# Queries and keys of a chunk by one matmul each, laid out through a DRAM image and GpSimd copies

## Chip, core and metric

One NeuronCore of a Trainium2 chip runs the whole program; the other cores idle. The metric is the device time of one execution in microseconds. A profiled execution gives a trace of every instruction of TensorE, VectorE, ScalarE, GpSimd and of the DMA issues of SyncE (SP); its times are one execution's own.

## What is computed

Thirty-two batches of 256 tokens by 128 channels go through an adaptive layer norm, windowed attention with 16 heads of 8 channels, a residual, a second adaptive norm, and a mixture of 8 experts (top 2) with a residual. All in float32. The part that the change touches is how queries and keys come to be:

```python
h = _layernorm(x) * (1 + ca) + sa
q = (x @ Wq.T + bq).reshape(b, H, s, D)      # x here is h; D = 8, H = 16
k = (x @ Wk.T + bk).reshape(b, H, s, D)
mask = (j >= i - W_SIZE) & (j < i + W_SIZE)
scores = jnp.where(mask, einsum('bhid,bhjd->bhij', q, k), 0.0) * scale
out = einsum('bhij,bhjd->bhid', softmax(scores), v)
```

The reshape takes the 256 x 128 block of a batch in memory order, so a head is 16 consecutive tokens with all their channels: row r of head position i = 16 r + c holds channels 8c to 8c+7 of token 16 h + r.

## The kernel before

The attention part works on 16 **chunks** of two batches (512 tokens, `CT`). A chunk has 8 **groups** (`CG`) of 4 heads (`HG`). Groups run in a software pipeline, one per **slot**: `slot(it, g)` is written out once per engine, and every engine has its own order of statements in it. `over_groups` (L69) writes 16 slots out, loops over bodies of 16 slots (two chunks), writes the last body out and then 15 slots of tail. In slot G, TensorE makes the scores of group G (L1386, four heads, with an added mask term L1389), the row-shifted queries of group G-1 (L1434, L1437), the shifted transposed scores of G-2 (L1398), and weighs the values of G-3 (L1419). VectorE takes row maxima (L1010) and writes the shift (L1071), ScalarE copies `q_shift` (L1237) and takes exponentials (L1232), GpSimd clears the masked triangles (L668, L670), copies the shift into `e_arg` (L660) and does the residual work of finished batches (L694 to L733, by slot modulo 4) and the scatters to the experts' rows (L684).

TensorE multiplies in single-pass float32 ("fp32r") here, so queries and keys are split in a rounded high part and the rest. The 128 partitions of `q_pack` and `k_pack` are 4 heads x a slot of 32 rows: three times 8 channels (high and low parts in an order that makes high x high + low x high + high x low), and a row `SHIFT` = 24 that carries a one or the shift.

During the slots of chunk T the next chunk T+1 is **prepared** (`prep`):

- slot 0: `tokens` (L1329) transposes the normalised tokens, ScalarE's `modulate` (L1188) writes `hT`, `values` (L1336) projects the values, VectorE adds the bias; SP stores them (`store_v`) and later loads them in head layout (`load_v`, L466: two DMAs into `v_slot`, in pieces of 8 channels). `load_v` stands in slot 4 of SP's order and waits until the old contents have been used: by the weighing matmuls and by the mask matmul (`s_mk`, L1492, last of the old chunk's in slot 3).
- keys in slots 1 to 4, queries in slots 2, 3, 5 and 6 (`KEY_SLOTS`, `QUERY_SLOTS`): `project` (L1343) makes a quarter of the 16 columns c: a bias matmul (L1351) and 16 small matmuls (L1356) of 32 output rows each, with weights `w_slot` that repeat each head's 8 columns three times. ScalarE's `round_piece` (L1196) writes the rounded copy, VectorE's `pack` (L817) writes high or low parts into `k_pack` or `q_pack` with a strided output (L830).
- SP's `spread_k` (L477), in slot 5: four DMAs of 256 KB copy `k_pack` into the block-diagonal `k_diag`. The first scores of the next chunk wait for them (`s_kd`) and for all query pieces (`s_q`).

SP issues in the order of its slots, and a wait there holds all that follows. In the first chunks SP also issues eight `late_load`s (experts' weights and padding rows) in slots 6 to 13. A setup ahead of slot 0 loads weights, makes the modulation, prepares the bias operands (L950 to L978) and prepares chunk 0.

Of the kernel before, what the change touches and what calls it, by code (L numbers as in the profile page):

```python
# [5 lines left out]
P = 128  # L6
F32 = mybir.dt.float32
# [8 lines left out]
H, D = 16, 8  # L16
# [13 lines left out]
CQ = C // 4  # L30
# [19 lines left out]
POOL_SETUP = 35  # L50

KEY_SLOTS, QUERY_SLOTS = (1, 2, 3, 4), (2, 3, 5, 6)
FIN = 4

DVE_SILU, DVE_WEIGHTS, DVE_MOD, DVE_COLUMNS, DVE_BIAS, DVE_ROWS, DVE_LATE = 3, 13, 15, 19, 48, 54, 56
# [64 lines left out]
def build(nc, x, wq, bq, wk, bk, wv, bv, w_gate, w1, b1, w2, b2, cond, wmod, out):  # L120
    with ExitStack() as ctx:
# [18 lines left out]
        x_mid = dram("x_mid", [NB, S, E])  # L140

# [20 lines left out]
        low_mask = sb("low_mask", [P, 2])  # L162
        quad = sb("quad", [P, 1])
        bias_ind = sb("bias_ind", [P, 4, P], BF16)


        w_slot = sb("w_slot", [P, 2, C, SLOT])
        wvT = sb("wvT", [P, E])
        experts = sb("experts", [P, NE, EXP])
        bias_lhs = sb("bias_lhs", [P, 2, CQ, P], BF16)  # L170
# [14 lines left out]
        rounded = sb("rounded", [P, 2, 4, P], F32R)  # L185
# [6 lines left out]
        with ExitStack() as setup:  # L192
            w_nat = passing(setup, "w_nat", [P, 3, E])

            bias_row = passing(setup, "bias_row", [3 * 4, 2, CQ, D])
            bias_rest = passing(setup, "bias_rest", [3 * 4, 2, CQ, D])
            bias_part = passing(setup, "bias_part", [3 * 4, 3, 2, CQ, D], BF16)
            bias_mine = passing(setup, "bias_mine", [3 * 4, 3, 2, CQ, D], BF16)
            part_row = passing(setup, "part_row", [P, 3])
            bias_bits = passing(setup, "bias_bits", [P, 1], I32)  # L200
# [104 lines left out]
        s_bias = sem("s_bias")  # L305
# [10 lines left out]
        s_rq = sem("s_rq")  # L316
        s_rk = sem("s_rk")
# [83 lines left out]
        NLD = 6  # L401
# [37 lines left out]
        def _(sp):  # L439
            for n, w in enumerate((wk, wq, wv)):  # L440
                sp.dma_start(w_nat[:, n, :], w).then_inc(s_ld, 16)
            sp.dma_start(bv_all[:, :], bv.rearrange("(o e) -> o e", o=1).to_broadcast([P, E])).then_inc(s_ld, 16)
# [11 lines left out]
            for n, b in enumerate((bk, bq)):  # L454
                for a in range(3):
                    sp.dma_start(bias_row[4 * a:4 * a + 4, n, :, :],
                                 b.rearrange("(q c d) -> c q d", c=4, d=D)).then_inc(s_bias, 16)
# [18 lines left out]

            def spread_k(u, par):  # L477
                apart(sp, s_k, CQ * (u + 1))
# [9 lines left out]
            load_v(0, 0)  # L488
            sp.wait_ge(s_pool0, 6)
# [16 lines left out]
            def slot(it, g):  # L506
# [6 lines left out]
                if s == 1 and live(T + 1, CHUNKS) and live(T, CHUNKS):  # L513
                    store_v(T + 1)
# [1067 lines left out]
```

## Time and profile before

| | |
|---|---|
| median of 3 runs | 1300.9 us (1299.66 to 1304.05) |
| the profiled execution | 1304.94 us; its span 1303.2 us |
| mean granted TensorE clock | 0.94 |
| first scores | 61.6 us |
| slots 0 to 127 | 61.6 to about 907 us |
| busy: TensorE, VectorE, ScalarE, GpSimd | 83%, 71%, 55%, 52% |
| hardware DMA queue | 79.1 MB, 28.6% of 16 engines |

The page gives shares of the whole span; it mixes setup, attention and experts. To read one chunk, the trace is cut at the matmul L1434, which stands once in every slot a short way behind its first scores; that start is called the slot's **mark** below. TensorE's columns name a line, the tiles and how many instructions were merged; a float32 matmul shows as two instructions. "idle before" names what ended an engine's wait. The clock column is the granted share of 2.4 GHz. In the issue table of the page, a `k_diag` DMA has 256 KB and a `late_load` 130, 256, 256 and 64 KB.

### The profile page before, as it was taken

The page shows a single profiled execution, that of the slowest core. Times are in us where ns is not written, and L with a number is a line of the kernel's source. Part 1 is how long each engine was busy: PE and PEld are TensorE (multiplying, and loading weights), DVE is VectorE, ACT ScalarE, POOL GpSimd, SP SyncE. Part 2 cuts the span into 40 slices and gives each one's busy share as a digit, 9 for nine tenths or more (in the row PEclk, how much of TensorE's full clock was granted, in tenths as well). Part 3 has the DMA queues.
Part 4 walks back from the last instruction along what each step waited for, and adds up shares of the span by engine and source line. Part 5 has one row for each costly group of instructions (what it writes and reads, how often), then busy time and mean ns, then how long its engine had stood idle before and what let it go on. Part 6 is the DMA issues. An engine that isn't in the chain of part 4 may idle for free. (4 is left out here: it accounts for less than half of the span.)

```text
span 1303.2 us, 38798 instructions
## 1 busy us (share of the span) xinstructions
PE 1084.8 (83%) x11911; PEld 882.2 (68%) x12034; DVE 926.3 (71%) x3058; ACT 714.4 (55%) x1779; POOL 676.1 (52%) x1027
## 2 busy tenths in 40 slices
PE   1599999989979979997998999998359999999930
PEld 0477677766767767676776777766249888888820
DVE  6677888968869877896987889777444555555546
ACT  0256666656656656665665666666225555555510
POOL 7013455546545564554564655667724544554543
PEclk9899999989989999998998999999569999999975
DMA  1337433313324132241422423220162222222258
GB/s 37 53 56 200 81 62 78 69 42 64 65 53 87 46 65 49 69 87 41 69 48 58 79 60 69 41 74 28 41 182 70 75 73 79 73 77 73 63 156 253
DMA packets 268804, 99.17 MB, mean 76 GB/s; under 512 B 142720, under 2 KB 263112, under 8 KB 268648
## 3 DMA queue, kind: packets, MB, share of 16 engines
q1 hardware_dynamic: 259944, 79.11, 28.6%
q0 software_dynamic: 8704, 17.97, 4.0%
q8 instruction: 99, 1.62, 0.5%
q14 instruction: 57, 0.47, 0.1%
HBM read 48.55 MB, written 31.70 MB: 62 GB/s over the span
## 5 line engine op out<-in xcount | busy, mean ns | idle before, releaser
L668 POOL TENSOR_SCALAR_AFFINE_SELECT probs<-probs 128x512 f32<-128x512 f32 x128 | 81.4, 636 | 314.0 <-ACT probs L1232 313.9
L746 POOL DMA_INDIRECT y_token<-y_out,dest x144 | 143.8, 999 | 160.2 <-DVE row_gate L1156 80.3
L1010 DVE TENSOR_REDUCE row_max<-pS1b 128x2 f32<-128x512 f32 x256 | 174.4, 681 | 59.6 <-PE pS1b L1389 57.3
L1010 DVE TENSOR_REDUCE row_max<-pS1a 128x2 f32<-128x512 f32 x256 | 175.3, 685 | 48.2 <-PE pS1a L1389 44.9
L1232 ACT ACTIVATE probs<-pS2b 128x512 f32<-128x512 f32 x256 | 154.2, 602 | 81.8 <-PE pS2b L1398 81.6
L1386 PE MATMUL pS1a<-k_diag,q_pack 128*128 128x256 f32 x512 | 130.0, 334 | 40.1 <-issue 27.6
L1232 ACT ACTIVATE probs<-pS2a 128x512 f32<-128x512 f32 x256 | 154.4, 603 | 2.7 <-PE pS2a L1398 2.0
L1551 PEld LDWEIGHTS pO<-w_ring,hidT 128*128 128x128 f32 x1152 | 138.3, 193 | 20.5 <-issue 17.8
L1551 PE MATMUL pO<-w_ring,hidT 128*128 128x128 f32 x1152 | 143.1, 278 | 9.4 <-DVE y_sum L1172 9.3
L684 POOL DMA_INDIRECT x_expert<-h_rows,row_i x128 | 130.0, 1016 | 34.6 <-issue 34.6
L1419 PE MATMUL pO<-probs,v_slot 128*32 128x256 f32 x2048 | 138.7, 389 | 0.0
L1398 PE MATMUL pS2b<-q_shift,k_diag 128*128 128x256 f32 x512 | 125.5, 327 | 1.0 <-ACT probs L1232 0.8
L1386 PEld LDWEIGHTS pS1a<-k_diag,q_pack 128*128 128x128 f32 x512 | 79.4, 195 | 67.2 <-issue 37.8
L1398 PE MATMUL pS2a<-q_shift,k_diag 128*128 128x256 f32 x512 | 122.6, 321 | 0.0
L1306 ACT ACTIVATE y_out<-y_sum,row_gate 128x128 f32<-128x128 f32 x144 | 50.0, 394 | 127.8 <-DVE y_sum L1172 127.8
L1386 PE MATMUL pS1b<-k_diag,q_pack 128*128 128x256 f32 x512 | 117.4, 311 | 1.1 <-DVE row_max L1010 1.0
L1237 ACT ACTIVATE q_shift<-pB 128x256 fp32r<-128x256 f32 x128 | 49.2, 385 | 121.4 <-PE pB L1437 120.1
L1386 PEld LDWEIGHTS pS1b<-k_diag,q_pack 128*128 128x128 f32 x512 | 79.5, 193 | 42.0 <-issue 36.7
L1139 DVE COPY w_ring<-experts 128x1156 f32 x72 | 55.9, 777 | 52.8 <-issue 39.0
L1419 PEld LDWEIGHTS pO<-probs,v_slot 128*32 128x32 f32 x2048 | 56.4, 110 | 37.4 <-issue 4.1
L1398 PEld LDWEIGHTS pS2b<-q_shift,k_diag 128*128 128x128 f32 x512 | 80.2, 197 | 1.8 <-ACT probs L1232 1.8
L670 POOL TENSOR_SCALAR_AFFINE_SELECT probs<-probs 128x512 f32<-128x512 f32 x128 | 81.3, 635 | 0.0
(234 smaller groups left out, 2583.7 us busy)
## 6 DMA issues: line engine op xcount, KB each, us to landing
k_diag<-k_pack SPq DMA_DIRECT2D x64, 256.0 KB
xs<-x_expert SPq DMA_DIRECT2D x72, 130.0 KB, 2.2
fin_y<-y_token SPq DMA_DIRECT2D x32, 256.0 KB, 4.0
x_in<-in_L_attn_x_dram SPq DMA_DIRECT2D x16, 256.0 KB, 3.2
v_rows<-xn SPq DMA_DIRECT2D x16, 256.0 KB, 2.3
v_slot<-v_rows SPq DMA_DIRECT2D x32, 128.0 KB, 6.5
x_res<-in_L_attn_x_dram SPq DMA_DIRECT2D x32, 128.0 KB
experts<-in_L_ffn_W_dram SPq DMA_DIRECT2D x16, 256.0 KB, 4.6
```

Of the source, the lines that this page charges most:

```text
L668: pool.affine_select(out=pr[:, :, P:2 * P], in_=pr[:, :, P:2 * P], compare_op=ALU.is_ge, fill=0.0, base=0, pattern=[[0, HG], [-1, P]], cha ...
L670: pool.affine_select(out=pr[:, :, 2 * P:3 * P], in_=pr[:, :, 2 * P:3 * P], compare_op=ALU.is_ge, fill=0.0, base=-1, pattern=[[0, HG], [1, P]],
L684: pool.indirect_dma_start(x_expert[:, :], bass.IndirectOffsetOnAxis(ap=row_i[:, b, k, e:e + 1], axis=0), h2_rows[:, b, e, k, :], None).the ...
L746: pool.indirect_dma_start(y_token[:, :], bass.IndirectOffsetOnAxis(ap=dest[:, (u - 1) % SU, k:k + 1], axis=0), y_out[:, (u - 1) % 2, k, :] ...
L1010: dve.tensor_reduce(row_max[:, g % 2, h, :], pS1[h % 2][:, :].rearrange("p (k j) -> p k j", k=NBLK), AX_X, ALU.max).then_inc(s_red, 1)
L1139: dve.tensor_copy(w_ring[:, r, :], experts[:, bass.ds(e, 1), :].rearrange("p o n -> p (o n)")).then_inc(s_w, 1)
L1232: act.activation(probs[:, g % 2, h, :], pS2[h % 2][:, :], ACT.Exp).then_inc(s_exp, 1)
L1306: act.activation(y_out[:, q, k, :], y_sum[:, q, k, :], ACT.Copy, scale=row_gate[:, (u - 1) % SU, k:k + 1]).then_inc(s_yout, 1)
L1386: pe.matmul(pS1[h % 2][:, k * S:(k + 1) * S], q_pack[:, par, s, k * P:(k + 1) * P], k_diag[:, par, s, h, :], start=True, stop=False, skip_ ...
L1398: last = pe.matmul(pS2[h % 2][:, k * S:(k + 1) * S], k_diag[:, g2 // CG, g2 % CG, h, k * P:(k + 1) * P], q_shift[:, g % 2, :], start=True, ...
L1419: last = pe.matmul(pO[SLOT * h:SLOT * h + SLOT, 0:S], v_slot[:, g3 // CG, k, g3 % CG, h, :], probs[:, (g - 3) % 2, h, k * S:(k + 1) * S], ...
L1551: last = pe.matmul(pO[:, k * E:(k + 1) * E], hidT[:, q, c, k * P:(k + 1) * P], w, start=(c == 0), stop=(c == HC - 1))
```

## The change

For each chunk, `project(u, n)` is now one plain float32 matmul for keys and one for queries, both in slot 1: weights `w_dc` with output rows in the order (channel, c), 512 columns in the order (head, group, r). ScalarE writes `high` (rounded, with the bias), VectorE writes `low` as the remainder, over `hT`. SP writes three parts of 256 KB of them into a DRAM tensor `images[n]` whose rows are those of the head slots; the constant row was written once in the setup. It reads the image back (1 MB) into `stage`, one tile for keys and queries in turn, and GpSimd copies it in 4 pieces of 512 elements a partition, reading with a step of 128 elements, into `k_pack` or `q_pack`. The bias matmuls and all their setup go. `spread_k` moves from slot 5 to slot 6, behind the read of the query image. The weighing matmuls stand ahead of the last scores in slots 0 and 1 only (before: 0, 2, 3, 5, 6). The first score matmul of a bank alone carries `start`. The scores wait for query pieces two groups at a time.

```diff
@@ sync
+            for n in range(2):
+                sp.wait_ge(s_const, n + 1)
+                sp.dma_start(images[1 - n], (q_pack[:, 0, :, :], stage[:, :, :, :])[n].bitcast(F32)).then_inc(s_img[1 - n], 16)
...
+            def write_image(u, n):
+                apart(sp, s_hi[n], u + 1)
+                apart(sp, s_lo[n], u + 1)
+                apart(sp, s_img[n], 16 + 16 * PARTS * u)
+                apart(sp, s_stage[n], 16 * u)
+                for part in range(PARTS):
+                    piece = low if part == 1 + n else high
+                    sp.dma_start(images[n].rearrange("(h s) i -> h (s i)", h=HG)[:, part * D * S * CG:(part + 1) * D * S * CG]
+                                 .rearrange("h (p i) -> p h i", p=P),
+                                 piece[:, :, :, :].bitcast(F32).rearrange("p h g r -> p h (g r)")).then_inc(s_img[n], 16)
+
+            def read_image(u, n):
+                apart(sp, s_img[n], 16 + 16 * PARTS * (u + 1))
+                if n == 1:
+                    apart(sp, s_k, PIECES * (u + 1))
+                else:
+                    apart(sp, s_q, PIECES * u)
+                sp.dma_start(stage[:, :, :, :].bitcast(F32).rearrange("p c g r -> p (c g r)"), images[n]).then_inc(s_stage[n], 16)
...
+                if s == 3 and live(T + 1, CHUNKS) and live(T, CHUNKS):
+                    write_image(T + 1, 0)
                 if s == 4 and live(T + 1, CHUNKS) and live(T, CHUNKS):
                     load_v(T + 1, 1 - par)
-                if s == KEY_SLOTS[-1] + 1 and live(T + 1, CHUNKS) and live(T, CHUNKS):
+                    read_image(T + 1, 0)
+                    write_image(T + 1, 1)
+                if s == 5 and live(T + 1, CHUNKS) and live(T, CHUNKS):
+                    read_image(T + 1, 1)
+                if s == 6 and live(T + 1, CHUNKS) and live(T, CHUNKS):
                     spread_k(T + 1, 1 - par)
@@ gpsimd
+            def unpack(u, n, i, par):
+                apart(pool, s_stage[n], 16 * (u + 1))
+                if i == 0:
+                    if n == 0:
+                        apart(pool, s_kd, 16 * HG * u)
+                    else:
+                        apart(pool, s_qs, CG * (u - 1))
+                dst = k_pack if n == 0 else q_pack[:, par, :, :]
+                pool.tensor_copy(dst[:, GP * i:GP * i + GP, :].rearrange("p g (r c) -> p g r c", r=R),
+                                 stage[:, :, GP * i:GP * i + GP, :].rearrange("p c g r -> p g r c")).then_inc(s_q if n else s_k, 1)
...
+                if s in (4, 5, 6, 7) and live(T + 1, CHUNKS) and live(T, CHUNKS):
+                    for i in range(PIECES // 2):
+                        unpack(T + 1, s // 6, PIECES // 2 * (s % 2) + i, 1 - par)
@@ vector
+            dve.wait_ge(s_const, 1)
+            dve.tensor_scalar(stage[:, :, :, :].rearrange("p c g r -> p (c g r)"),
+                              q_pack[:, 0, :, :].bitcast(F32).rearrange("p g i -> p (g i)"),
+                              shift_row[:, 0:1], None, ALU.add).then_inc(s_const, 1)
...
+            def remainder(u, n):
+                dve.wait_ge(s_hi[n], u + 1)
                 if n == 0:
...
+                    dve.wait_ge(s_pB, 2 * u + 2)
                 else:
...
+                    dve.wait_ge(s_img[0], 16 + 16 * PARTS * (u + 1))
...
+                dve.scalar_tensor_tensor(out=low.rearrange("p h g r -> p (h g r)"), in0=pP[n][:, :],
+                                         scalar=bias_dc[:, n:n + 1],
+                                         in1=high[:, :, :, :].bitcast(F32).rearrange("p h g r -> p (h g r)"),
+                                         op0=ALU.add, op1=ALU.subtract).then_inc(s_lo[n], 1)
...
+                if prep and s == 2:
+                    remainder(T + 1, 0)
+                if prep and s == 4:
+                    remainder(T + 1, 1)
@@ scalar
+            def round_high(u, n):
+                act.wait_ge(s_pB if n else s_pA, 2 * u + 2)
+                if n == 1:
+                    act.wait_ge(s_img[0], 16 + 16 * PARTS * (u + 1))
+                    act.wait_ge(s_lo[0], u + 1)
...
+                act.activation(high[:, :, :, :].rearrange("p h g r -> p (h g r)"), pP[n][:, :], ACT.Identity,
+                               bias=bias_dc[:, n:n + 1]).then_inc(s_hi[n], 1)
...
+                if prep and s == 1:
+                    round_high(T + 1, 0)
+                if prep and s == 3:
+                    round_high(T + 1, 1)
@@ tensor
-                pe.matmul(pP[n][:, :], bias_lhs[:, n, i, :], bias_ind[:, :, :].rearrange("p c n -> p (c n)"),
-                          start=True, stop=False, skip_group_check=True)
-                heads = hT[:, :].rearrange("p (g h r) -> p h g r", h=HG, r=R)
-                for c in range(4):
-                    for h in range(HG):
-                        last = pe.matmul(pP[n][SLOT * h:SLOT * h + SLOT, c * P:(c + 1) * P].rearrange("p (g r) -> p g r", r=R),
-                                         w_slot[:, n, 4 * i + c, :], heads[:, h], start=False, stop=(c == 3),
-                                         skip_group_check=True)
-                last.then_inc(s_pB if n else s_pA, 1)
+                pe.matmul(pP[n][:, :].rearrange("p (h g r) -> p h g r", h=HG, r=R), w_dc[:, n, :],
+                          hT[:, :].rearrange("p (g h r) -> p h g r", h=HG, r=R), start=True, stop=True).then_inc(s_pB if n else s_pA, 1)
...
-                if s in QUERY_SLOTS or s == 0:
+                if s < 2:
                     weigh_values()
...
-                if s not in QUERY_SLOTS and s != 0:
+                if s >= 2:
                     weigh_values()
```

## Rows read from the trace of the kernel before

**Rows 1.** Page, engines: busy us (share of span), instructions

```profile
PE 1084.8 (83%) x11911; PEld 882.2 (68%) x12034; DVE 926.3 (71%) x3058; ACT 714.4 (55%) x1779; POOL 676.1 (52%) x1027
```

**Rows 2.** Stretches by engine: us, busy (instructions), TensorE clock, DMA share, GB/s

```profile
715.98:767.89 51.91, 48.39 (x628) 38.13 (x636) 44.38 (x149) 34.61 (x84) 30.72 (x53) 1.00 0.33 65
767.89:819.40 51.51, 48.25 (x629) 38.13 (x636) 44.30 (x149) 34.46 (x84) 30.82 (x53) 1.00 0.34 66
819.40:869.82 50.42, 46.65 (x617) 36.84 (x623) 41.20 (x128) 31.98 (x78) 30.50 (x53) 1.00 0.31 62
813.89:819.40 5.51, 5.50 (x53) 4.58 (x54) 3.34 (x9) 3.87 (x9) 3.45 (x8) 1.00 0.01 3
869.82:907.13 37.31, 34.13 (x314) 25.97 (x315) 30.13 (x111) 24.32 (x63) 26.58 (x44) 1.00 0.13 40
216.83:275.23 58.40, 50.37 (x629) 40.03 (x636) 44.39 (x149) 34.84 (x84) 30.70 (x53) 0.94 0.29 60
```

**Rows 3.** Groups, VectorE: operation, count | busy us, mean ns | idle before

```profile
L830 DVE SCALAR_TENSOR_TENSOR k_pack<-rounded,low_mask,pPa 128x512 fp32r<-128x512 f32 x64 | 71.9, 1124 | 3.6 <-ACT rounded L1198 3.1
```

**Rows 4.** TensorE in time, a preparing chunk: start us, us, line, tiles

```profile
766.72 1.05 PE L1340 MATMUL pPb<-wvT,hT 128*128 128x128 f32 x8
767.53 0.48 PE L1386 MATMUL pS1a<-k_diag,q_pack 128*128 128x256 f32 x2
...
768.26 0.46 PE L1398 MATMUL pS2a<-q_shift,k_diag 128*128 128x256 f32 x2
768.56 0.40 PE L1386 MATMUL pS1b<-k_diag,q_pack 128*128 128x256 f32 x2
...
769.87 0.48 PE L1398 MATMUL pS2a<-q_shift,k_diag 128*128 128x256 f32 x2
...
771.53 0.51 PE L1386 MATMUL pS1b<-k_diag,q_pack 128*128 128x256 f32 x2
...
780.87 0.36 PE L1434 MATMUL pB<-q_pack,ident_r 128*128 128x256 f32 x1
...
783.17 0.69 PE L1492 MATMUL pB<-v_slot,tri 128*128 128x144 f32 x4
```

**Rows 5.** DMA issues of SP's queue in that chunk: start us, us

```profile
784.13 4.13 SPq L474 DMA_DIRECT2D v_slot<-v_rows  x2
```

**Rows 6.** Stretches of 2 us in that chunk: the last two columns are DMA

```profile
790.00:792.00 2.00, 1.84 (x39) 1.50 (x38) 1.48 (x3) 1.82 (x5) 1.72 (x3) 1.00 0.77 46
792.00:794.00 2.00, 2.00 (x25) 1.18 (x24) 1.97 (x5) 1.40 (x3) 1.53 (x6) 1.00 0.10 6
798.00:800.00 2.00, 1.84 (x40) 1.49 (x40) 1.90 (x10) 1.29 (x4) 0.80 (x2) 1.00 0.92 206
```

**Rows 7.** Stretch of 10 us in the last part of the kernel

```profile
1270.00:1280.00 10.00, 0.00 (x0) 0.00 (x0) 7.92 (x10) 0.00 (x0) 4.15 (x3) 0.50 1.06 300
```

**Rows 8.** Groups, GpSimd

```profile
L668 POOL TENSOR_SCALAR_AFFINE_SELECT probs<-probs 128x512 f32<-128x512 f32 x128 | 81.4, 636 | 314.0 <-ACT probs L1232 313.9
...
L660 POOL TENSOR_SCALAR e_arg<-nshift 128x8 f32<-128x8 f32 x128 | 32.3, 253 | 51.9 <-DVE nshift L1071 48.8 <-issue 1.4
...
L729 POOL TENSOR_TENSOR h2f<-h2f,ga_all 128x256 f32<-128x256 f32 x32 | 23.4, 731 | 5.7 <-POOL h2f L724 3.4
...
L425 POOL TENSOR_TENSOR fin_y<-fin_y 128x512 f32<-128x512 f32 x4 | 5.8, 1455 | 28.5 <-DMA fin_y<-y_token 28.5
```

**Rows 9.** Setup in time: VectorE, SP's queue, TensorE

```profile
7.50 12.90 DVE L773 TENSOR_SCALAR c_exp<-c_exp 128x128 f32<-128x128 f32 x1 [7.38 <-ACT c_exp L1186]
...
38.81 0.41 SPq L463 DMA_DIRECT2D v_rows<-xn  x1
41.15 3.78 SPq L474 DMA_DIRECT2D v_slot<-v_rows  x2
53.50 4.01 SPq L482 DMA_DIRECT2D k_diag<-k_pack  x4
...
61.59 0.77 PE L1386 MATMUL pS1a<-k_diag,q_pack 128*128 128x256 f32 x2 [7.76 <-DMA k_diag<-k_pack]
```

More of the change, by code:

```diff
@@ L184, in build @@
         hT = sb("hT", [P, CT])
-        rounded = sb("rounded", [P, 2, 4, P], F32R)
+        high = sb("high", [P, HG, CG, R], F32R)
+        low = hT[:, :].bitcast(F32R).rearrange("p (h g r) -> p h g r", h=HG, g=CG)
+        stage = sb("stage", [P, C, CG, R], F32R)
         v_tok = xn
@@ L963, in _ @@
-            step(dve.tensor_copy(bias_part[:, 2, :, :, :], bias_rest[:, :, :, :]))
-            step(dve.tensor_scalar(bias_mine[:, 0, :, :, :], bias_part[:, 0, :, :, :], part_row[0:12, 0:1], None, ALU.mult))
-            for part in range(1, 3):
-                step(dve.scalar_tensor_tensor(out=bias_mine[:, part, :, :, :], in0=bias_part[:, part, :, :, :],
-                                              scalar=part_row[0:12, part:part + 1], in1=bias_mine[:, part - 1, :, :, :],
-                                              op0=ALU.mult, op1=ALU.add))
@@ L969, in _ @@
-            for n in range(2):
-                for part in range(3):
-                    dst = bias_lhs[0:12, n, :, :].rearrange("r q (h m) -> r q h m", h=HG)[:, :, :, part * D:(part + 1) * D]
-                    free_step(dve.tensor_copy(dst, bias_mine[:, 2, n, :, :].unsqueeze(2).broadcast_to([12, CQ, HG, D])))
-            free_step(dve.memset(bias_lhs[0:4, 0, :, :].rearrange("r q (h m) -> r (q h) m", h=HG)[:, :, SHIFT:SHIFT + 1], 1.0))
-            step(dve.tensor_scalar(row_bits[:, :], row_id[:, :], 3, None, ALU.bitwise_and))
@@ L976, in _ @@
-            step(dve.tensor_copy(quad[:, :], row_bits[:, :]))
-            for c in range(4):
-                free_step(dve.tensor_scalar(bias_ind[:, c, :], quad[:, 0:1].broadcast_to([P, P]), float(c), None, ALU.is_equal))
             assert dve0[0] == DVE_BIAS, dve0[0]
             values(0)
+            for n in range(2):
+                remainder(0, n)
             layer_terms(1, 1, 0)
-            for i in range(CQ):
-                pack(0, 0, i, 0)
-                pack(0, 1, i, 0)
             dve.wait_ge(s_dve0, DVE_BIAS)
@@ L1188, in modulate @@
             def modulate(u):
-                act.wait_ge(s_pA, (CQ + 1) * u + 1)
-                after(act, s_pB, (CQ + 1) * u)
+                act.wait_ge(s_pA, 2 * u + 1)
+                after(act, s_pB, 2 * u)
+                if not isinstance(u, int) or u > 0:
+                    act.wait_ge(s_img[1], 16 + 16 * PARTS * u)
                 for b in range(CB):
@@ L1211, in _ @@
             modulate(0)
-            for i in range(CQ):
-                round_piece(0, 0, i)
-                round_piece(0, 1, i)
+            for n in range(2):
+                round_high(0, n)
             normalise(1, 1)
```

144 lines of the change are left out of this document (57 added, 87 removed).

## The prediction, made before the changed kernel ran

> **What bounds the kernel now.** I read the engine table of the page first, then stretches of the trace cut at a fixed mark in each group (the matmul at L1434), then single engines in order of time. The span has a setup to 61.6 us, an attention part of 16 chunks of 8 groups to about 920 us, and an expert part that the change leaves alone. TensorE is the busiest engine [rows 1], and in a chunk that also prepares the next one it works 48 of 51.9 us with VectorE at 44 and GpSimd at 31 [rows 2]. The last chunk prepares nothing: its slots 1 to 7 take 37.3 us, where the same slots of a preparing chunk take 46.0 (51.51 less the 5.51 of slot 0) [rows 2]. So preparing costs about 8.7 us a chunk, and TensorE's order sets it. A chunk that ends at the turn of the loop over two chunks takes 58.4 us, because TensorE waits about 4.4 us for instructions and its clock then falls (mean 0.94) [rows 2]; there are five of those, six of about 51.9, and chunks 13 and 14 of 51.5 and 50.4 [rows 2]. What must be asked of the change is whether transfers stay out of it.
>
> **Removed.** Each of the eight projection pieces of a chunk stretches TensorE's order from 0.30 us (the start of the scores' L1398 to the next L1386, no piece between) to 1.66 us (with one) [rows 4]: 1.36 us each, 10.9 us a chunk. VectorE loses eight packs of 1.1 us [rows 3], ScalarE eight rounding copies; both lie beside TensorE's work and give the end nothing by themselves.
>
> **Added on the three compute engines.** Two matmuls of 512 columns: the values' four of 128 columns take 0.81 us together [rows 4], so 0.85 us each, 1.7 us a chunk, on the path. Two ScalarE copies and two VectorE remainders (at most 1.1 us, like the pack [rows 3]) replace eight of each, beside other work. From slot 2 on, the weighing matmuls move behind the last scores, which covers the wait for the shift row: I take 5.0 us a slot instead of the last chunk's 5.33 (37.31/7). TensorE alone would thus need 5.5 + 7 x 5.0 + 1.7 = 42.2 us a chunk. If nothing else came late, that is a gain of 9 to 10 us a chunk. I don't believe it, for the next reason.
>
> **The new loop through the transfers.** I count from the mark of slot 0: marks at 0, 5.5, 12.2, 17.2, then every 5.0 us.
> (a) The high and low parts of the keys are done in slot 2, and their image (768 KB) is written by about 20. That write is not late.
> (b) SP's queue then holds the two v_slot loads, which wait for the mask matmul (L1492) of slot 3. Today they are issued 3.3 us behind that slot's mark [rows 4, 5], in the new order at 20.5. They take 4.1 us of issue, and their small pieces keep the rings busy for 8.2 us, until 792.3 in the stretch shown [rows 5, 6]. The read of the key image (1 MB) is issued behind them, so its data start at 28.7. At 300 GB/s, the best rate in the trace for HBM rows [rows 7], it needs 3.5 us, plus 0.6 to land: 32.8.
> (c) GpSimd reaches the first key copies at about 28.5 and stands there until 32.8. Then follow two copies, three operations on h2f and x_new of at most 0.73 (2.1 us, 0.3 of gaps), e_arg 0.25, two selects at 0.636, two more copies [rows 8]: 32.8 + 3.9 + 4c, c being one copy.
> (d) Only then may SP read the query image into the same stage tile, and only behind it come x_res, ga_all, x_mid (320 KB) and the four spreads of slot 6, which must have landed before the first scores of the next chunk. Start and landing 2.0 us, read 3.5, small transfers 1.6, and 1 MB of spread at the 206 GB/s of today's [rows 6] 5.2: 12.3 us. A lone spread takes 8.1 us today from issue to first use [rows 9], so 12.3 for twice the bytes and more is no pessimist's figure.
> The chunk is the sum: 49.0 + 4c.
> **c is not in the trace**: no long GpSimd row reads with a step. From below, the select over 512 elements, one input, 0.64 us; from above, a two-input operation over 512 elements on GpSimd, 1.46 us [rows 8]. The copy has one input like the first but steps 512 bytes a read, so I take about the middle, 1.0. A gain is excluded, since the copy moves as many elements as the select. Chunk: 53.0 us (51.6 to 54.8).
>
> The Trainium skill (GPSIMD Engine Reference, Performance pitfalls for Q7 kernels) says that a read whose step exceeds 8 bytes costs about 2.9 instead of 1.9 cycles an element, 1.24 us for 512 at 1.2 GHz. No row here shows it; by it the chunk would be 54.0, inside the range above. The Trainium skill (DMA: Bandwidth & Descriptors, Anatomy of one DMA) put a DMA at 2.0 us plus its bytes over 436 GB/s; the trace's best is 300 [rows 7], and with the page's rate two reads would give back 2 us.
>
> **Other stalls in that loop.** VectorE's statistics of x_new in slot 5 stand ahead of the last maximum of the slot, and x_new now comes at 37.2 instead of about 30. The shift row follows at 38.7, TensorE's slot 6 waits for it from 32.2, and six idle microseconds may drop its clock, as the stop at the loop's turn does today (mean 0.94 in that chunk [rows 2]). That gives marks of about 38.8, 45.3 and 50.3: just under 53.0, so it costs nothing while the spread is later, and is the next bound behind it. At the turn of the loop it ends 4.4 later and cold: 57.2 against 58.4 today.
>
> **Setup.** VectorE's first operation with a fast SBUF mode stood 12.9 us until GpSimd's memsets had ended [rows 9]. The new fill of the stage tile (2048 elements) will stand there too, and memsets of about 1.3 us more come before: all behind it starts 2.4 us later, with what the smaller weight copies save taken off. From there: values stored 41.2 (38.81 today), v_slot loads issued 43.5, rings busy to 51.7, key image written 54.9 (768 KB at 300 GB/s and 0.6), read 60.4, four copies 64.4, then query read and spread 10.7 (12.3 without the small transfers): 75.1 against 61.6 [rows 9], +13.5 us. The removed bias preparation (4.5 us of VectorE) lay ahead of all this, but the v_slot loads now bound it; its gain is in the sum already.
>
> **Sum.** Setup +13.5. Chunks 0 and 1 carry the eight late loads (706 KB each, 2.4 us at 300 GB/s), now ahead of the spreads and between the images: +3 and +7. Chunks 2, 4 to 12 (even), 13 and 14: 8 x 53.0 less (6 x 51.9 + 51.5 + 50.4) = +11. Five turning chunks: -6. The last chunk, weighing moved: -2. Together +26.5 to +27. The profiled execution was 1304.94 us, 4 us above the median 1300.9; I add to the median: 1328 us.
>
> **Rivals.** (1) *The transfers stay hidden.* If the image read runs between the small v_slot pieces rather than behind them, it lands 5.5 us behind its own issue at 24.6, at 30.1, and the chunk is 50.3 with c = 1.0, 48.9 with 0.64; with reads overlapping the spread, 47. For it speaks that the DMA share under the v_slot loads is only 0.77 [rows 6], against it that all come from one queue. Around 3 us off 13 chunks: 1328 - 38 = 1290; at the far end 1265. This is the faster side; it decides once the loop of (b) to (d) falls under 51.5. (2) *The image reads run at the spread's rate*, 206 GB/s instead of 300: +1.7 us for each read, 3.4 a chunk, and +3.4 in the setup. 13 x 3.4 + 4 = +48: 1376. For it: scatters, stores and spreads share the rings here, and the 300 were measured with idle engines. (3) *In between*, the loop and TensorE's saving cancel, setup included: 1297 to 1305. (4) The change doesn't relieve TensorE, because the two wide matmuls wait for each other: nothing in the rows speaks for it, 1 in 100, counted with (2).
>
> **Chances.** Forecast (1305 to 1350) 0.42, rival 2 (above 1350) 0.25, rival 1 (below 1297) 0.25, in between 0.08. Within 0.3% is 1297 to 1305, about what a measurement of this kernel tells from no change. Faster 0.25, same 0.08, slower 0.67. The range leaves out the far end of rival 1 and that of rival 2: 1278 to 1388.
>
> **What would show it.** In the profile after: GpSimd idle before its first key copy of a chunk on the stage read, 3 to 5 us; TensorE idle at the first scores of a chunk on k_diag<-k_pack, where it has none in today's chunks; VectorE idle before the x_new statistics of slot 5; a chunk from mark to mark of 53 us; the first scores at about 75 us; a copy near 1.0 us. The forecast falls if the chunks measure under 51.5, or if the key copies find their tile ready.

## Result: 1404 us against 1302, and the profile after

The changed kernel takes 1404.1 us (median of 4 runs, 1395.4 to 1409.9), the kernel before 1302.5 beside it: ratio 1.078, 95% interval 1.072 to 1.084. Forecast: 1328, range 1278 to 1388. The sign is right, the size missed by 76 us.

The page after, its engines and clock:

```profile
span 1403.1 us, 30883 instructions
PE 1027.4 (73%) x7875; PEld 822.9 (59%) x7875; DVE 880.8 (63%) x2933; ACT 671.8 (48%) x1683; POOL 808.5 (58%) x1155
PEclk9678898978989898897888889888957999999975
```

TensorE has lost 57 us of work against [rows 1], less than the 9.2 us of every preparing chunk would give, in part because more of the rest runs at the low clock: mean 0.866 over the span, 0.940 before. Added up over the clock's stretches in the two traces, TensorE is busy 170 us at 1.2 GHz, 55 before. At 2.4 GHz this work would take half the time, so by estimate the low clock adds 85 us to its busy time, where it added 27 before. The waits of the whole trace name the chain (engine, line, what it waited for: total, times, longest):

```profile
PE pB L1452 <- DVE nshift L1093: 162.8, 41, 10.6
DVE stats L890 <- POOL x_new L782: 139.9, 32, 8.9
POOL k_pack L689 <- DMA stage<-images: 105.1, 16, 31.9
PE pS1a L1404 <- DMA k_diag<-k_pack: 42.9, 3, 31.4
```

GpSimd stands for the key image (31.9 of the 105.1 us in the setup), VectorE's statistics stand for x_new, TensorE for the shift row. The wait for the spread keys, which the forecast made the bound, is the setup's 31.4 and two more, 11.5 us together. A slot's mark is now the matmul L1452, the same one as L1434 before. Chunk 13 is a plain chunk, one that does not end at the turn of the loop; its windows from mark to mark, slots 0 to 7, against the 51.51 of [rows 2]:

```profile
core 0: us, PE busy (x) PEld busy (x) DVE busy (x) ACT busy (x) POOL busy (x), PEclk, DMA share, GB/s
846.58:852.16 5.58, 5.58 (x53) 4.63 (x53) 4.85 (x9) 4.52 (x11) 5.02 (x8) 1.00 0.01 3
852.16:859.37 7.21, 6.36 (x49) 4.17 (x47) 4.33 (x9) 4.31 (x11) 5.78 (x12) 1.00 0.20 58
859.37:866.47 7.10, 5.15 (x46) 3.85 (x46) 6.04 (x24) 3.17 (x8) 4.62 (x6) 1.00 0.73 209
866.47:871.87 5.40, 5.31 (x50) 4.12 (x51) 4.79 (x23) 4.03 (x10) 2.02 (x4) 1.00 0.17 36
871.87:876.16 4.29, 4.29 (x41) 3.35 (x42) 3.95 (x10) 3.50 (x9) 3.60 (x7) 1.00 0.59 36
876.16:890.87 14.71, 4.91 (x46) 3.62 (x45) 6.43 (x21) 3.89 (x11) 9.05 (x14) 0.74 0.54 131
890.87:898.18 7.31, 7.31 (x45) 6.18 (x46) 6.03 (x30) 3.14 (x7) 2.87 (x4) 0.60 0.83 249
898.18:904.40 6.22, 5.61 (x54) 4.11 (x52) 5.89 (x22) 5.23 (x15) 5.73 (x9) 1.00 0.87 166
```

Slot 5 is the loss: 14.7 us with 4.9 of TensorE in it, then a slot 6 that TensorE fills, but at the low clock (mean 0.60). The four engines in order of time there (SP's queue, GpSimd, VectorE, TensorE), where [rows 5] and [rows 4] showed the queue and TensorE before:

```profile
869.73 3.77 SPq L475 DMA_DIRECT2D v_slot<-v_rows  x2
873.77 3.23 SPq L495 DMA_DIRECT2D stage<-images  x1
...
890.87 0.33 SPq L495 DMA_DIRECT2D stage<-images  x1
```

```profile
883.09 2.02 POOL L689 CAST k_pack<-stage 128x512 fp32r<-128x512 f32 x2 [5.29 <-DMA stage<-images]
...
886.70 0.72 POOL L782 TENSOR_TENSOR x_new<-h2f,x_res 128x256 f32<-128x256 f32 x1
...
888.76 2.03 POOL L689 CAST k_pack<-stage 128x512 fp32r<-128x512 f32 x2
```

```profile
887.45 0.49 DVE L890 BATCH_NORM_STATS2 stats<-x_new 128x6 f32<-128x128 f32 x2 [8.06 <-POOL x_new L782]
887.86 0.38 DVE L101 TENSOR_TENSOR r_tmp<-rstd 128x4 f32<-128x4 f32 x1
888.27 0.55 DVE L103 SCALAR_TENSOR_TENSOR r_tmp<-r_tmp,half_var 128x4 f32<-128x4 f32 x1
888.86 0.96 DVE L105 SCALAR_TENSOR_TENSOR rstd<-r_tmp,rstd 128x4 f32<-128x4 f32 x1
```

```profile
890.87 0.58 PE L1452 MATMUL pB<-q_pack,ident_r 128*128 128x256 f32 x1 [9.69 <-DVE nshift L1093]
```

The read of the key image is issued behind the v_slot loads and lands 9.1 us later; GpSimd, which has stood 5.3 us for it, starts at 883.09, x_new follows at 887.4, and VectorE, after 8.1 us of waiting, needs 3.4 more until the shift row is there. Of these, three small operations (L101 to L105) take 2.0 us; behind the mark, from 891.24, the same three take 0.5.

### The profile page after: what moved, and what is told of

It reads as the page before. It is cut to its first block and busy times, and to the rows that moved or that the text cites. A ratio compares the mean times of both kernels' runs of the same rounds, so it can differ in the third digit from the quotient of the medians.

```text
span 1403.1 us, 30883 instructions
## 1 busy us (share of the span) xinstructions
PE 1027.4 (73%) x7875; PEld 822.9 (59%) x7875; DVE 880.8 (63%) x2933; ACT 671.8 (48%) x1683; POOL 808.5 (58%) x1155
## 3 DMA queue, kind: packets, MB, share of 16 engines
q8 instruction: 66, 1.08, 0.3%
## 5 line engine op out<-in xcount | busy, mean ns | idle before, releaser
L714 POOL TENSOR_SCALAR_AFFINE_SELECT probs<-probs 128x512 f32<-128x512 f32 x128 | 82.2, 642 | 189.0 <-ACT probs L1258 188.9
L1404 PE MATMUL pS1a<-k_diag,q_pack 128*128 128x256 f32 x512 | 139.7, 356 | 64.0 <-DMA k_diag<-k_pack 42.9
L1452 PE MATMUL pB<-q_pack,ident_r 128*128 128x256 f32 x128 | 52.2, 408 | 167.3 <-DVE nshift L1093 162.8
L1404 PEld LDWEIGHTS pS1a<-k_diag,q_pack 128*128 128x128 f32 x512 | 86.0, 208 | 111.6 <-issue 80.9
L1416 PE MATMUL pS2b<-q_shift,k_diag 128*128 128x256 f32 x512 | 136.2, 350 | 1.4
L1416 PE MATMUL pS2a<-q_shift,k_diag 128*128 128x256 f32 x512 | 134.1, 347 | 0.0
L1452 PEld LDWEIGHTS pB<-q_pack,ident_r 128*128 128x128 f32 x128 | 26.8, 210 | 179.4 <-DVE nshift L1093 171.8
L689 POOL CAST k_pack<-stage 128x512 fp32r<-128x512 f32 x64 | 65.5, 1051 | 105.1 <-DMA stage<-images 105.1
L890 DVE BATCH_NORM_STATS2 stats<-x_new 128x6 f32<-128x128 f32 x64 | 15.6, 285 | 139.9 <-POOL x_new L782 139.9
L1404 PEld LDWEIGHTS pS1b<-k_diag,q_pack 128*128 128x128 f32 x512 | 89.2, 214 | 20.7 <-issue 12.3
```

The costliest lines, as they stand in the source:

```text
L689: pool.tensor_copy(dst[:, GP * i:GP * i + GP, :].rearrange("p g (r c) -> p g r c", r=R), stage[:, :, GP * i:GP * i + GP, :].rearrange("p c ...
L714: pool.affine_select(out=pr[:, :, P:2 * P], in_=pr[:, :, P:2 * P], compare_op=ALU.is_ge, fill=0.0, base=0, pattern=[[0, HG], [-1, P]], cha ...
L1404: pe.matmul(pS1[h % 2][:, k * S:(k + 1) * S], q_pack[:, par, s, k * P:(k + 1) * P], k_diag[:, par, s, h, :], start=(k == 0), stop=False, s ...
L1416: last = pe.matmul(pS2[h % 2][:, k * S:(k + 1) * S], k_diag[:, g2 // CG, g2 % CG, h, k * P:(k + 1) * P], q_shift[:, g % 2, :], start=True, ...
L1452: pe.matmul(pB[:, 0:S], ident_r[:, :], q_pack[:, g1 // CG, g1 % CG, :], start=True, stop=False, skip_group_check=True)
```

## The experiments

Each is an edit of the changed kernel ("after"). The runs of the kernel before beside them had medians of 1299.3 to 1301.6 us; ratios are to these, with their 95% intervals.

**First four: which link of the chain costs.** The statistics of x_new behind the shift row, in VectorE's slot:

```diff
-                if j == 1 and live(B - 2, NB):
-                    batch_stats(B - 2, b)
...
                 if j == 1 and live(B - 2, NB):
+                    batch_stats(B - 2, b)
                     batch_mean(B - 2)
```

> Edit on the changed kernel: VectorE's statistics of x_new go behind the slot's fourth maximum and the shift row, where they stood between the third and the fourth maximum. Theory A (the chunk is set in slot 5: the statistics wait for x_new, the shift row waits behind them, TensorE idles 9.7 us and restarts at the low clock): the idle of 9.7 us at L1452 goes, TensorE stays warm, and the next things that come late are GpSimd's e_arg and selects of slot 5 (887.4 and 888.8 in chunk 13) and then the key spread; a plain chunk of about 55.5 us instead of 57.9, in all about 1370 us. Rival B (the spread of the keys at the end of the transfers sets the chunk, as the prediction had it, and the stall in slot 5 only fills time that would be spent waiting anyway): chunk 57 to 58, 1395 to 1405 us, the idle moves to the first scores of a chunk on k_diag. Rival C (nothing but the stall is late): chunk about 48 to 50, 1290 us.

The copies last in GpSimd's slots (the `if s in (4, 5, 6, 7)` block of unpack moved to the end of the slot):

> Edit on the changed kernel: GpSimd's copies from the stage tile stand last in their slots (4 to 7), behind x_new and the h2 operations, where they stood ahead of them. Theory A: x_new comes at about 879.5 instead of 887.4 in the count of chunk 13, the stall in slot 5 goes; GpSimd still stands until the stage tile has landed (about 883), so e_arg and the selects of slot 5 end at 886.5 instead of 888.8, the query read and the spread come 2 us earlier; TensorE then waits for k_diag at the first scores of a chunk: chunk about 54 us, in all about 1350 us. Rival B (the spread sets the chunk already): 1375 to 1395, only the 2 us by which the spread is earlier. Rival D (what costs is GpSimd's copies beside VectorE, wherever they stand): 1395 to 1405.

The key image read ahead of the v_slot loads:

```diff
                 if s == 4 and live(T + 1, CHUNKS) and live(T, CHUNKS):
-                    load_v(T + 1, 1 - par)
                     read_image(T + 1, 0)
+                    load_v(T + 1, 1 - par)
                     write_image(T + 1, 1)
```

> Edit on the changed kernel: SP issues the read of the key image ahead of the two v_slot loads, where it stood behind them. Theory A (the read waits behind the v_slot loads in the queue, GpSimd stands for it, x_new is late): the stage tile lands at about 875.5 instead of 883 in the count of chunk 13, GpSimd no longer stands, x_new comes at 882; TensorE's wait in slot 5 falls from 9.7 to about 3 us with the clock kept, and the spread lands some 5 us earlier: chunk about 52 us, in all about 1320 us. Rival E (the read's own time is what is long, the queue in front of it not): GpSimd still stands 3 us or more, chunk 56 to 57, 1385 us or more.

> The three edits together (statistics behind the shift row, stage copies last in their slots, key image read ahead of the v_slot loads). Theory A: no stall is left inside slots 4 to 7; the bound is then the chain key copies, query read, spread, which TensorE meets at the first scores of a chunk on k_diag: chunk about 51 us, in all about 1310 us. If nothing else came late (rival C): chunk 45 to 47, about 1260 us. If contention of GpSimd's copies with VectorE sets the pace (rival D): 1340 us or more.

| edit | us | ratio to before |
|---|---|---|
| statistics behind the shift row | 1389.0 | 1.070 (1.065 to 1.075) |
| copies last in the slot | 1395.8 | 1.071 (1.066 to 1.076) |
| image read ahead | 1334.9 | 1.026 (1.022 to 1.031) |
| all three | 1346.2 | 1.037 (1.033 to 1.040) |

The queue order alone is worth 69 us of the 101.6: theory A of that run (52 us a chunk, 1320 us) against rival E, though the gain came out smaller (a plain chunk of 53.3 us, 1334.9). With it the read is issued at slot 3, GpSimd finds its tile ready (no wait in the row) and VectorE's 8.1 us fall to 1.1; the kernel with the read ahead:

```profile
816.91 2.12 POOL L689 CAST k_pack<-stage 128x512 fp32r<-128x512 f32 x2
```

```profile
821.38 0.48 DVE L890 BATCH_NORM_STATS2 stats<-x_new 128x6 f32<-128x128 f32 x2 [1.13 <-POOL x_new L782]
```

```profile
824.80 0.58 PE L1452 MATMUL pB<-q_pack,ident_r 128*128 128x256 f32 x1 [3.86 <-DVE nshift L1093]
```

Moving the statistics gained only 15 us, and its interval overlaps that of the changed kernel (1.072 to 1.084). It is neither theory A's 1370 nor rival B's 1395 to 1405: the wait changed its place. TensorE now stands for VectorE's maxima a little later, and then for the spread, which was close behind all along (in chunk 13 of the changed kernel it lands 1.4 us ahead of the end of the chunk):

```profile
882.78 0.80 PE L1403 MATMUL pS1a<-k_diag,q_pack 128*128 128x256 f32 x2 [8.73 <-DVE row_max L1030]
...
893.72 0.50 PE L1403 MATMUL pS1a<-k_diag,q_pack 128*128 128x256 f32 x2 [0.99 <-DMA k_diag<-k_pack]
```

The 8.73 us were not expected. x_new, and with it VectorE's statistics, is late wherever they stand, and what stands behind them moves with them: here the first maximum of slot 6, of which TensorE needs the bank. The copies put last gained 8 us, which is inside the noise, and not theory A's 50; that is rival D's range, and the upper edge of rival B's. x_new came early, but TensorE then waited 6.3 and 3.1 us for k_diag at the first scores behind chunks 12 and 13. All three together were 11 us worse than the read alone, clear of noise. Theory A (1310) and rival C (1260) miss; rival D had 1340 or more. Rows of that kernel show what rival D named, a single small operation of VectorE that stands until two copies in a row have ended; how much of the 11 us that is, no run tells.

```profile
834.36 1.93 DVE L859 SCALAR_TENSOR_TENSOR mean_off<-mean_var,rstd 128x4 f32<-128x4 f32 x1
...
842.68 2.36 DVE L101 TENSOR_TENSOR r_tmp<-rstd 128x2 f32<-128x2 f32 x1
```

**Second four: what the copies cost once the queue is mended.** All on the kernel with the read ahead (1334.9). The copies on ScalarE:

```diff
+            def unpack_act(u, n, i, par):
...
+                act.copy(dst[:, GP * i:GP * i + GP, :].rearrange("p g (r c) -> p g r c", r=R),
+                         stage[:, :, GP * i:GP * i + GP, :].rearrange("p c g r -> p g r c")).then_inc(s_q if n else s_k, 1)
```

> On top of the kernel with the key image read ahead of the v_slot loads (1334.9 us, plain chunk 53.5): the eight copies of a chunk out of the stage tile are done by ScalarE at the end of its slots 4 to 7, not by GpSimd. Theory D (what is left is GpSimd's copies: they make x_new late, and while one runs VectorE's small operations with two inputs in SBUF stand, 0.4 to 1.0 us instead of 0.16, up to 2.4 us behind two copies in a row): VectorE's small operations come back to 0.16 us, TensorE's wait of 3.9 us at L1452 in slot 5 and the low clock behind it go, plain chunk 48 to 49, in all 1265 to 1280 us. Rival F (ScalarE, with 1.1 us more in a slot, becomes late: exponentials and the shift row's copy behind the stage tile): chunk 51 to 54, 1310 to 1340 us. Rival G (the remaining time is the transfers' and the setup's): 1325 to 1335 us, with the idle time on k_diag.

Consecutive reads and writes:

```diff
-                pool.tensor_copy(dst[:, GP * i:GP * i + GP, :].rearrange("p g (r c) -> p g r c", r=R),
-                                 stage[:, :, GP * i:GP * i + GP, :].rearrange("p c g r -> p g r c")).then_inc(s_q if n else s_k, 1)
+                pool.tensor_copy(dst[:, GP * i:GP * i + GP, :].rearrange("p g i -> p (g i)"),
+                                 stage[:, :, :, :].rearrange("p c g r -> p (c g r)")[:, GP * S * i:GP * S * i + GP * S]).then_inc(s_q if n else s_k, 1)
```

> On top of the kernel with the key image read ahead: GpSimd's copies read 512 consecutive elements of the stage tile instead of stepping 512 bytes, and write them consecutively; the rearrangement into head slots is left out, so what is multiplied afterwards is not the reference's. It measures the disputed cost c alone. If the step costs (the Trainium skill's rule for reads with a step over 8 bytes), a copy falls from 1.05 to about 0.64 us, as the select of the same size, and two of them hold GpSimd 1.3 instead of 2.05 us; a chunk 1 to 2 us shorter, 1310 to 1322 us in all. If the step costs nothing, the copy stays at 1.05 and the time at 1335.

The setup's v_slot loads moved behind `spread_k(0, 0)`, on the ScalarE version:

> The kernel with the read ahead and the copies on ScalarE, and in the setup the v_slot loads of the first chunk behind the images and the spread instead of ahead of the key image. The prediction put the rings' time on these loads in the setup's path: by it the first scores come about 8 us earlier than in the kernel with the read ahead (first mark at 73 instead of 81), and the total is 8 us below that of the kernel without this edit. Rival: the setup hangs on the remainders and the images' chain, the loads being beside them: 0 to 3 us.

Read ahead and statistics behind the shift row:

> The kernel with the read ahead, and VectorE's statistics of x_new behind the shift row. Theory A (x_new's statistics still hold the shift row): TensorE's 3.9 us at L1452 in slot 5 fall by the 1.1 us of VectorE's wait and 0.5 of the statistics, the slots 1 by some 0.9: chunk 51 to 52, 1305 to 1320 us. Theory D (the small operations locked out beside GpSimd's copies hold it): they stand ahead of the shift row as before and only slide earlier, chunk 52.5 to 53.5, 1325 to 1335 us.

ScalarE version 1321.4 (1.016; 1.014 to 1.019); consecutive copies 1307.1 (1.004; 1.003 to 1.006); setup edit 1316.7 (1.015; 1.010 to 1.020); read and statistics 1322.3 (1.017; 1.015 to 1.018), between theory A's 1305 to 1320 and theory D's 1325 to 1335. The copies, engine by engine (groups of instructions: count, busy time and mean ns), after, with consecutive reads, on ScalarE:

```profile
L689 POOL CAST k_pack<-stage 128x512 fp32r<-128x512 f32 x64 | 65.5, 1051 | 105.1 <-DMA stage<-images 105.1
```

```profile
L689 POOL CAST k_pack<-stage 128x512 fp32r<-128x512 f32 x64 | 37.9, 620 | 29.4 <-DMA images<-high 29.4
```

```profile
L1248 ACT CAST k_pack<-stage 128x512 fp32r<-128x512 f32 x60 | 62.9, 1099 | 0.0
```

The step in the read costs 0.43 us a copy, and that is 28 us of the kernel, more than was expected of it (1310 to 1322). On ScalarE the copies left VectorE alone (the means of L101, L103 and L105 went from 210, 251 and 320 to 171, 169 and 169 ns), slots 5 and 6 took 6.1 and 6.6 us, and rival F took the gain back, with 9.0 and 7.5 us for slots 7 and 0: q_shift waits behind the query copies, which first stand for the query image.

```profile
814.43 2.01 ACT L1248 CAST q_pack<-stage 128x512 fp32r<-128x512 f32 x2 [0.52 <-DMA stage<-images]
816.35 0.38 ACT L1271 ACTIVATE q_shift<-pB 128x256 fp32r<-128x256 f32 x1
```

```profile
816.88 0.41 PE L1508 MATMUL pB<-ident,oT 128*128 128x128 f32 x2 [2.33 <-ACT q_shift L1271]
```

The setup edit brought the first scores from 72.4 to 65.3 us (7 of the 8 forecast), so the v_slot loads did stand in the setup's path. The total fell by 4.7 us, less than the noise of the two kernels.

**Third four: what is left, and a control.** Reading 16 consecutive elements and writing with a step:

```diff
-                pool.tensor_copy(dst[:, GP * i:GP * i + GP, :].rearrange("p g (r c) -> p g r c", r=R),
-                                 stage[:, :, GP * i:GP * i + GP, :].rearrange("p c g r -> p g r c")).then_inc(s_q if n else s_k, 1)
+                pool.tensor_copy(dst[:, GP * i:GP * i + GP, :].rearrange("p g (r c) -> p g c r", r=R),
+                                 stage[:, :, GP * i:GP * i + GP, :].rearrange("p c g r -> p g c r")).then_inc(s_q if n else s_k, 1)
```

> The kernel with the key image read ahead (1334.9 us), and each GpSimd copy takes the same elements in another order: it reads 16 consecutive elements of the stage tile and writes them 64 bytes apart, where it read with a step of 512 bytes and wrote consecutively. The output is the same. If only the step of the read costs, a copy falls from 1.05 us to about 0.62, as in the kernel with consecutive reads and writes, and the total to 1305 to 1310 us. If a step on the write side costs as much, the copy stays at 1.05 and the total at 1335.

> Four edits together on the changed kernel: key image read ahead of the v_slot loads, copies that read consecutively, statistics of x_new behind the shift row, first v_slot loads behind the spread in the setup. With a copy at 0.62 us: 1307 less 12 (statistics) less 5 (setup) is 1290 us, under the kernel before; with a copy at 1.05 us: 1317 us. If the statistics' gain and the shorter copies' gain are the same microseconds of slot 5: 1300 us.

> The four edits, and VectorE's remainders of keys and queries in slots 2 and 4 also behind the shift row (0.74 us each), where they stood ahead of it. If VectorE's order sets the marks of slots 2 and 4: 1 us off a chunk, 14 us in all. If the images then come late instead (written 1.5 us later): no gain, within 3 us of the kernel with the four edits.

The control is the kernel before with the statistics' edit:

> Control: the kernel before, with only the statistics of x_new behind the shift row. There VectorE waits 20.2 us in all for x_new (32 pairs). If these hold the shift row there too, 5 to 15 us less (1287 to 1296); if TensorE's own order sets its chunks, as the prediction read them, within 3 us of 1301.

The turned-round copy still takes 1.065 us, so a step on the write side costs as much. Yet the total is 1324.3 (1.020; 1.017 to 1.022), 11 us under the expected 1335; the two intervals just touch, and why, these runs don't tell. The four edits give 1313.6 (1.011; 1.008 to 1.014), close to the 1317 written for a copy at 1.05. With the remainders behind the shift row it is 1313.6 as well: slot 2 fell from 7.1 to 5.9 us, and later slots gave it back. The control is at 0.999 (0.998 to 1.001): in the kernel before, VectorE's order is not late, as the prediction read it. The same edit gains 12 us in the kernel with the read ahead.

**Last four: GpSimd's time or its port.** Two theories are left for what the copies cost: the time that they hold GpSimd, and the time that VectorE stands beside them (the lock). Key copies on ScalarE, query copies on GpSimd:

> On the changed kernel: key image read ahead of the v_slot loads, the four key copies on ScalarE at the end of its slots 4 and 5, the four query copies on GpSimd as in the changed kernel, first v_slot loads behind the spread. In the kernel with all eight copies on ScalarE slots 4 to 6 took 16.9 us, but TensorE waited 2.3 and 1.9 us in slots 6 and 7 for q_shift behind the query copies. If these waits go and nothing else comes: 4 us a chunk less, 1260 to 1275 us, under the kernel before. If the query copies on GpSimd cost as much again by locking VectorE in slots 6 and 7: 1305 to 1320 us.

Fills in the place of the copies, first two, then one:

```diff
+                flat = dst[:, GP * i:GP * i + GP, :].bitcast(F32).rearrange("p g i -> p (g i)")
+                pool.memset(flat, 0.0).then_inc(s_mm, 1)
+                apart(pool, s_mm, 2 * PIECES * u + PIECES * n + i + 1)
+                pool.memset(flat[:, 0:288], 0.0).then_inc(s_q if n else s_k, 1)
```

> On the kernel with the read ahead (1334.9 us): each GpSimd copy is replaced by two fills of the same tile, 512 and 288 elements, that together hold GpSimd about as long (1.05 us) but read nothing from SBUF. The heads' keys and queries are then zeros: the rearrangement and all that is computed from it is left out, the transfers stay. If the cost of the copies is VectorE's two-input operations locked out beside a reading GpSimd: these fall to 0.16 us and the total to 1305 to 1315 us. If it is GpSimd's own time ahead of x_new: 1330 to 1340 us, as with the copies.

> As the one with two fills, but one fill of 512 elements (about 0.53 us): GpSimd's time halved, nothing read; keys and queries again zeros. By the lock theory within 5 us of the kernel with two fills (1300 to 1315 us); by the theory of GpSimd's time 25 to 30 us under it.

> The kernel with the key copies on ScalarE and the query copies on GpSimd, and the statistics of x_new behind the shift row. If x_new still comes late in slots 1 and 5: 5 to 12 us under the kernel without this edit. If x_new is there in time with GpSimd free in slots 4 and 5: within 3 us of it.

The copy with a step is the only row of this table that keeps the rearrangement:

| on GpSimd, in place of each copy | us | ratio to before |
|---|---|---|
| copy with a step, 1.05 to 1.08 us | 1334.9 | 1.026 |
| two fills, 0.53 and 0.34 us and a wait between | 1322.2 | 1.016 (1.015 to 1.018) |
| copy without a step, 0.62 us | 1307.1 | 1.004 |
| one fill, 0.53 us | 1294.1 | 0.995 (0.993 to 0.997) |

Each theory alone misses: two fills were to give 1305 to 1315 by the lock and 1330 to 1340 by GpSimd's time, and one fill was to stay within 5 us of two by the lock; it came out 28 us under, as by GpSimd's time. The shorter operation is worth 28 us, with a read and without one: some 30 us for each microsecond of a pair of copies (2.05 to 1.2 us, or 1.93 to 0.99). The kind that reads takes 13 us more at either length, of which 4 to 6 are that its pairs are 0.1 to 0.2 us longer. So by estimate about 8 us are the lock's and the rest GpSimd's time; the intervals leave 3 to 6 us either way on the 13, so this split is rough. With the key copies on ScalarE the time is 1318.0 (1.014; 1.012 to 1.017), and 1319.6 with the statistics moved too: not 1260 to 1275, but the range that was written for query copies that lock VectorE in slots 6 and 7. GpSimd now stands 34 us in all for the query image, and then selects, query copies and o_tmp run back to back from 815.8 to 819.8, just where VectorE wants to write the shift row:

```profile
816.11 3.75 DVE L1093 SCALAR_TENSOR_TENSOR nshift<-row_max,nfloor 128x8 fp32r<-128x8 f32 x1
```

No version that keeps the rearrangement beat the kernel before.

## Why the prediction was right or wrong

**Setup: right.** First scores at 75.9 us (75.1 forecast); v_slot loads issued at 43.0 (43.5), read of the key image issued at 54.3 (54.9), of the query image at 64.1 (64.4).

**c: right, with luck.** It measured 1.05 us for 1.0. The 1.0 was the middle between 0.64 and 1.46, not worked out from a row with a step.

**Steps (b) and (c) of the loop: right in mechanism, and late.** In chunk 13 the read's first packet starts at 877.67, just as the last small piece of the v_slot loads ends (877.60), and its last one ends at 882.48: 4.8 us, 218 GB/s, where 300 and 3.5 us were forecast. Moving it ahead of these loads gave 69 us. The sentence of the prediction on the Trainium skill's 2.0 us plus bytes over 436 GB/s (DMA: Bandwidth & Descriptors, Anatomy of one DMA) rests on a fit of DMAs that GpSimd issues. By it a read of 1 MB takes 4.4 us, an estimate; SyncE's reads of the query image took 5.7 us from issue to landing (median), and the measurement decides. Times in chunk 13 from slot 0's mark (846.58):

| | forecast | measured |
|---|---|---|
| v_slot loads issued | 20.5 | 23.2 |
| key image there, first copy | 32.8 | 36.5 |
| second key copies done | 40.7 | 44.2 |
| spread landed | 53.0 | 56.4 |
| x_new there | 37.2 | 40.8 |
| mark of slot 6 | 38.8 | 44.3 |
| marks of slot 7 and of the next slot 0 | 45.3, 50.3 | 51.6, 57.8 |

**The step that failed first is "TensorE alone": 5.0 us for slots 2 and on.** It took the last chunk, which prepares nothing, as the pace of all three engines. In slot 2 TensorE's own work is 5.15 us, as forecast, but VectorE works 6.0 us (four maxima, the routing of a batch, the remainder), TensorE waits 1.9 us for the shift row, and the slot takes 7.1; slot 1 takes 7.2 (6.7 forecast). Part of VectorE's 6.0 is time in which it stands: operations of the routing, two at L934 and one at L937, last until GpSimd's selects end, 0.69 and 0.56 us, where they take 0.25 and 0.17 in slot 6.

```profile
863.76 0.69 DVE L934 TENSOR_TENSOR chosen<-expert_id,top_atf 128x16 f32<-128x16 f32 x2
864.48 0.56 DVE L937 TENSOR_TENSOR chosen_b<-chosen 128x16 bf16<-128x16 f32 x1
...
863.77 0.66 POOL L714 TENSOR_SCALAR_AFFINE_SELECT probs<-probs 128x512 f32<-128x512 f32 x1 [1.64 <-ACT probs L1258]
864.38 0.63 POOL L716 TENSOR_SCALAR_AFFINE_SELECT probs<-probs 128x512 f32<-128x512 f32 x1
...
866.47 0.39 PE L1452 MATMUL pB<-q_pack,ident_r 128*128 128x256 f32 x1 [1.91 <-DVE nshift L1093]
```

That puts the v_slot loads 2.7 us later, and the slower read puts the image one more, for 3.7 us. Steps (c) and (d) then have their forecast lengths: 7.7 for 7.9, and 12.2 for 12.3. This is read from the rows of one chunk; the one run that moved VectorE's work out of slot 2 did so in the kernel with four edits, where it took 1.2 us off the slot and nothing off the chunk. Rival 1 (the image read between the small pieces) fell by the packets above. With the read ahead of the loads a plain chunk measures about 53, not 50.3: in chunk 13 the mark of slot 5 stands at 30.7 (27.2 forecast), and slot 5 takes 9.65 us.

**The second is "just under 53.0, so it costs nothing".** The stall of slot 5 was described as it happened, but mis-sized. From x_new to the mark of slot 6 it is 3.5 us, not 1.6. Most of the difference is that VectorE's small operations stand beside GpSimd: 0.38 and 0.55 us beside the two selects (887.58 to 888.81), 0.96 beside the first copy, 0.36 for the shift row beside the second, in place of 0.16 each. Slots 6 and 7 then take 13.5 us, not 11.5, slot 6 at a mean clock of 0.60. It ends at 57.8, behind the spread's 56.4. Two chains within 1.4 us of each other are also one reason why taking one away gained 15 us and not 100. So the stretch that bounds the chunk is this stall, and not the transfers up to the spread, as the forecast had it.

**In sums.** Eight plain chunks 461.9 us (424 forecast: +38), five turning ones 315.6 (286: +30), chunks 0 and 1 +13 instead of +10, setup and last chunk +1.7 together, and 1.6 for the median beside it: 74 of the 76 missed; the part behind the attention is 1.2 us longer. The five chunks at the loop's turn were to gain 6 us and lost 24: each is 5.9 us over its forecast, a plain one 4.7.

**Rival 2** (image reads at 206 GB/s, 1376) is not what happened, though its number is nearer: by it a read takes 7.2 us from issue to landing, and the query image's took 5.7 (5.5 forecast).

**Left open:** what holds the version with four edits at 51.7 us a plain chunk with 9.2 us less TensorE work. Its rows show VectorE in slot 2, stretched small operations in slots 5 to 7, a wait of 1.6 us for k_diag and a clock of 0.57 in slot 6; no run took these apart. The clock may be the largest: that version's TensorE is busy 178 us at 1.2 GHz, where the kernel before has 55. Kept as before it would save up to 61 us, an estimate and an upper bound, as TensorE is not always what bounds; the version is 14 us over the kernel before.

## What to carry to other kernels

Price a slot by every engine's work in that slot, not by the pace of a stretch in which the others had less to do. A transfer that others wait for goes ahead of small-piece loads in the same queue if these are needed later. When a chain is forecast within a microsecond or two of the bound, it is the bound as soon as one of its terms is off; put both into the range. And count an operation of VectorE with two inputs in SBUF at the length of the GpSimd operation that it will run beside, if that one reads SBUF.

## What the runs showed of the hardware

- Beside a GpSimd operation that reads SBUF, VectorE's small operations with two inputs in SBUF stood until it ended. Counted between 90 and 900 us by what GpSimd was doing when they began: with GpSimd idle 0.16 us (0.19 in the kernel with two fills), beside a select 0.38 us on average in the kernel before (61 of them) and 0.46 with the read ahead (87), beside a copy 0.72 (56), beside a fill 0.16 (105 with two fills, 49 with one). Behind operations in a row it was 1.93, 2.36 and 3.75. Maxima from PSUM kept their 0.68 beside copies. Operations with one input stood too, and beside fills as well: L90 took 0.16 us with GpSimd idle, 0.72 beside copies, 0.59 beside the single fill. The Trainium skill (SBUF — State Buffer, SBUF: two separate sides) says that the two engines' shared port pair is an exclusive lock held for the whole instruction. It holds a VectorE operation with two SBUF inputs back only against a GpSimd operation that reads SBUF, and one in a 2-port mode against any. The trace agrees for the first; whether L90 runs in such a mode, no row shows.
- A step of 512 bytes in the read took a GpSimd copy of 512 elements from 0.62 to 1.05 us, a step of 64 bytes in the write to 1.065. The Trainium skill (GPSIMD Engine Reference, Performance pitfalls for Q7 kernels) has about 1.9 cycles an element, and 2.9 for a read with a step over 8 bytes: by estimate 0.81 and 1.24 us for 512 at 1.2 GHz. The difference of 0.43 is what was measured; both measured levels are 0.19 lower, and they decide.
- ScalarE's copy with the same step took 1.10 us, where its activation of 128x512 from PSUM takes 0.60.
- After 9.7 idle microseconds TensorE's next slot ran at a mean granted clock of 0.60, and after 3.9 at 0.65. After the 1.9 us of slot 2 the next slot ran at 1.00 in the changed kernel and at 0.74 in the one with the read ahead, so the length of the last stall alone does not tell what it costs.
